# One loop for edge counting, normalisation and the first transform of a graph network

### What does this kernel compute?

```python
edge_index = jnp.stack([src, dst])                 # sorted by dst
h = jnp.maximum(_layernorm(x, axis=-1), 0.0)
# block 0: twice
h = x @ W
deg = jax.ops.segment_sum(jnp.ones_like(dst, dtype=h.dtype), dst, num_segments=n_nodes)  # with self-loops
dinv = jnp.where(deg > 0, jax.lax.rsqrt(deg), 0.0)
norm = dinv[src] * dinv[dst]
msgs = h[src] * norm[:, None]
out = jax.ops.segment_sum(msgs, dst, num_segments=n_nodes) + b
# block 1 also needs the count of edges by (relation, dst)
```

### Which lines change?

Layer-normalisation statistics come from ScalarE's row sums during the preparation. The loop over tiles now holds the counting of tile t, the turning and splitting of the normalised tile t, and the products of tile t-1. One-hots of four columns lie in four buffers; destination and relation of all four are compared in one instruction each. The transform's sums are evicted without scale, and a pass of its own multiplies by the inverse root of the degree and splits into two parts. The split of the first weights moves into the preparation. GpSimd copies four records at a time.

```diff
-        oh = h_flat[:, n_eq:n_eq + ohw].bitcast(BF16).rearrange("p (u n) -> p u n", u=2)
+        oh = raw_flat[:, 0:2 * ohw].bitcast(BF16).rearrange("p (u n) -> p u n", u=QUAD)
...
+        def first_turn(k):
+            return ps[:, 3 + k // 2, (k % 2) * P:(k % 2 + 1) * P]
+
+        def first_group(g):
+            return ps[:, 3 + g, 0:2 * P].rearrange("p (k n) -> p k n", k=2)
+
+        first_acc = ps[:, 6:8, 0:HF]
+        turn_blocks = ((3, 0, 4), (4, 4, 8), (5, 8, NT))
...
+            sp.wait_ge(x_ready, 16 * 4)
+            for t in range(NT):
+                if t >= 2:
+                    sp.wait_ge(LN.read, t - 1)
+                sp.dma_start(x_in[:, t % 2, :], x_state[t * P:(t + 1) * P, :]).then_inc(x_land[t % 2], 16)
+            sp.wait_ge(pre.rec_ready, 1)
+            sp.dma_start(h_act[:], x_state.rearrange("(t p) d -> p t d", p=P)).then_inc(LN.x, 16)
...
+            split_high(w_no["L0a"], 0, pre.const, 16)
+            for t in range(NT):
+                xt = x_in[:, t % 2, :]
+                act.wait_ge(x_land[t % 2], 16 * (t // 2 + 1))
+                act.activation(xw[:, 0, 0, 0:D], xt, ACT.Copy, scale=-1.0 / D, accum_out=x_mean[:, t:t + 1]).then_inc(LN.chain, 1)
+                act.wait_ge(LN.chain, t + 1)
+                act.activation(xw[:, 0, 1, 0:D], xt, ACT.Square, bias=x_mean[:, t:t + 1], accum_out=x_dev[:, t:t + 1])\
+                   .then_inc(LN.read, 1)
+            act.wait_ge(LN.read, NT)
+            act.activation(x_rstd, x_dev, ACT.Sqrt, bias=consts[:, 0:1], scale=1.0 / D).then_inc(LN.root, 1)
+            F = T["L0a"]
+
+            def evacuate(t):
+                q1 = act.value_load(ctl_quad[0:1, ds(t + 1, 1)], min_val=0, max_val=QMAX)
+                act.wait_ge(C.mm, q1 * QUAD + QUAD)
+                act.wait_ge(C.turned, 3 * t)
+                act.activation(adj_t, ps_flat[:, 0:NP], ACT.Copy, accum_out=deg[:, ds(t, 1)]).then_inc(C.evac, 1)
+
+            def first_relu(t):
+                act.activation(tile_rows(h_act, t), tile_rows(h_act, t), ACT.Relu, bias=x_shift[:, ds(t, 1)],
+                               scale=x_rstd[:, ds(t, 1)]).then_inc(LN.act, 1)
+
+            def first_high(t, busy):
+                for g in range(KG):
+                    act.wait_ge(F.turned, KG * t + (g + 1))
+                    if busy:
+                        act.wait_ge(F.mm, KG * t + (g + 1 - KG))
+                    act.activation(h_t[:, 0, 2 * g:2 * g + 2, :], first_group(g), ACT.Copy).then_inc(F.high, 1)
+
+            def raw_out(t):
+                act.wait_ge(F.mm, KG * t + KG)
+                act.activation(halves(tile_rows(h_act, t)), first_acc, ACT.Copy).then_inc(LN.raw, 1)
+
+            def turned_out(t):
+                for k, (bank, b0, b1) in enumerate(turn_blocks):
+                    act.wait_ge(C.turned, 3 * t + (k + 1))
+                    act.activation(adj[:, b0:b1, ds(t * P, P)], ps[:, bank, 0:(b1 - b0) * P].rearrange("p (s d) -> p s d", d=P),
+                                   ACT.Copy).then_inc(C.copied, 1)
+
             act.wait_ge(pre.tile_ctl, 2)
-            act.wait_ge(pre.const, 16)
-            with act.Fori(0, NT) as t:
-                q1 = act.value_load(ctl_quad[0:1, ds(t + 1, 1)], min_val=0, max_val=QMAX)
-                act.wait_ge(C.mm, q1 * QUAD + 2)
-                act.wait_ge(C.turned, t)
-                act.activation(adj_t, ps_flat[:, 0:NP], ACT.Copy, accum_out=deg[:, ds(t, 1)]).then_inc(C.evac, 1)
-                act.wait_ge(C.turned, t + 1)
-                act.activation(adj[:, :, ds(t * P, P)], ps_flat[:, 3 * 512:3 * 512 + NP].rearrange("p (s d) -> p s d", d=P),
-                               ACT.Copy).then_inc(C.copied, 1)
+            evacuate(0)
+            act.wait_ge(LN.x, 16)
+            act.wait_ge(LN.rstd, 1)
+            first_relu(0)
+            first_high(0, False)
+            act.wait_ge(pre.recs, 16)
+            turned_out(0)
+            for t in range(1, NT):
+                first_relu(t)
+            with act.Fori(1, NT) as t:
+                evacuate(t)
+                first_high(t, True)
+                raw_out(t - 1)
+                turned_out(t)
+            raw_out(NT - 1)
             act.wait_ge(C.evac, NT)
             act.activation(small[:, 7, 0:NT], deg[:], ACT.Sqrt).then_inc(C.root, 1)
-
-            split_high(w_no["L0a"], 0, C.evac, NT)
-            tile_pairs(act, lambda t, u, more, _: root_and_relu(LN, t, True))
-            transform("L0a")
+            act.wait_ge(C.dinv, 1)
+            with act.Fori(0, NT) as t:
+                act.activation(tile_rows(xw[:, 0, :, 0:D], t), tile_rows(h_act, t), ACT.Copy, scale=dinv[:, ds(t, 1)])\
+                   .then_inc(F.ohigh, 1)
...
             dve.tensor_copy(float_b, stage_b).then_inc(pre.floats, 1)
+            split_low(w_no["L0a"], 0)
             dve.wait_ge(pre.pe_step, 1)
...
-            link(dve.memset(self_hot[:, NP:NP + NR], 0.0))
+            dve.memset(zeros, 0.0).then_inc(C.self_hot, 1)
+            dve.wait_ge(LN.root, 1)
+            link(dve.reciprocal(x_rstd, x_rstd))
+            dve.tensor_tensor(x_shift, x_mean, x_rstd, ALU.mult).then_inc(LN.rstd, 1)
+            F = T["L0a"]
             with dve.Fori(0, NT) as t:
-
-                dve.wait_ge(C.turned, t)
-                dve.tensor_scalar(self_hot[:, 0:NP], iota_n[:], node_of[:, ds(t, 1)], None, ALU.is_equal)\
-                   .then_inc(C.self_hot, 1)
                 q0, q1, c0 = quads(dve, t)
                 with dve.Fori(q0, q1) as q:
-                    for k in range(QUAD):
+                    def source(k):
                         j = column(c0, q, q0, k)
-                        o = oh[:, k % 2]
-                        dve.wait_ge(C.mm, q * QUAD + (k + 1))
-                        dve.tensor_scalar(o[:, 0:P], iota_n[:, ds(t * P, P)], edge[:, 1, ds(j, 1)], None, ALU.is_equal)
-                        dve.tensor_scalar(o[:, P:P + NP], iota_n[:], edge[:, 0, ds(j, 1)], None, ALU.is_equal)
-                        dve.tensor_scalar(o[:, P + NP:ohw], iota_n[:, 0:NR], edge[:, 2, ds(j, 1)], None, ALU.is_equal)\
-                           .then_inc(C.hot, 1)
+                        return dve.tensor_scalar(oh[:, k, P:P + NP], iota_n[:], edge[:, 0, ds(j, 1)], None, ALU.is_equal)
+                    j = column(c0, q, q0, 0, ECP - QUAD)
+                    dve.wait_ge(C.mm, q * QUAD + 1)
+                    source(0)
+                    dve.wait_ge(C.mm, q * QUAD + QUAD)
+                    dve.tensor_tensor(oh[:, :, 0:P], iota_n[:, ds(t * P, P)].unsqueeze(1).broadcast_to([P, QUAD, P]),
+                                      edge[:, 1, ds(j, QUAD)].unsqueeze(2).broadcast_to([P, QUAD, P]), ALU.is_equal)
+                    dve.tensor_tensor(oh[:, :, P + NP:ohw], iota_n[:, 0:NR].unsqueeze(1).broadcast_to([P, QUAD, NR]),
+                                      edge[:, 2, ds(j, QUAD)].unsqueeze(2).broadcast_to([P, QUAD, NR]), ALU.is_equal)\
+                       .then_inc(C.hot, 1)
+                    for k in range(1, QUAD):
+                        source(k).then_inc(C.hot, 1)
+                dve.wait_ge(LN.act, t + 1)
+                dve.wait_ge(F.turned, KG * t)
+                dve.tensor_copy(rows[:, 2, :], tile_rows(h_act, t)).then_inc(F.copied, 1)
                 dve.wait_ge(C.evac, t + 1)
                 inv = tile_rows(inv_cnt, t)
                 dve.tensor_scalar(inv, ps_flat[:, NP:NP + NR], 1.0, None, ALU.max).then_inc(C.chain, 1)
                 dve.wait_ge(C.chain, t + 1)
                 dve.sem_inc(turn_taken, 1)
                 dve.reciprocal(inv, inv).then_inc(C.inv, 1)
+                for g in range(KG):
+                    dve.wait_ge(F.high, KG * t + (g + 1))
+                    dve.tensor_tensor(h_t[:, 1, 2 * g:2 * g + 2, :], first_group(g), h_t[:, 0, 2 * g:2 * g + 2, :].bitcast(F32),
+                                      ALU.subtract).then_inc(F.low, 1)
 
             dve.wait_ge(C.root, 1)
             dve.tensor_reduce(small[:, 6, 0:1], deg[:], AX.X, ALU.max).then_inc(C.deg_max, 1)
+            dve.reciprocal(dinv[:], small[:, 7, 0:NT]).then_inc(C.dinv, 1)
             dve.wait_ge(C.deg_turned, 1)
             dve.tensor_reduce(small[0:1, 5, 0:1], ps[0:1, 7, 0:P], AX.X, ALU.max).then_inc(C.deg_max, 1)
             dve.wait_ge(C.deg_max, 2)
             dve.tensor_scalar(ctl_low[:], small[0:1, 5, 0:1], float(HIGH_EXACT), None, ALU.is_gt).then_inc(C.low_ctl, 1)
-            dve.reciprocal(dinv[:], small[:, 7, 0:NT]).then_inc(C.dinv, 1)
-            split_low(w_no["L0a"], 0)
-
-            def first_norm(t, u, more, _):
-                dve.wait_ge(x_land[u], x_count("", t, u))
-                normalize(LN, t, rows[:, 1 + u, :], 2 * t)
-            tile_pairs(dve, first_norm)
-            dve.wait_ge(LN.act, NT)
-            transform("L0a")
+            dve.sem_inc(F.ofree, 2)
+            with dve.Fori(0, NT) as t:
+                dve.wait_ge(F.ohigh, t + 1)
```

(109 more changed lines are left out.)

### What does the profiler show before the change?

How to read it: one execution, slowest core, us unless ns; L and a number is a source line. 1 busy time by engine, 2 the same in 40 slices (tenths; PEclk the granted TensorE clock), 3 DMA queues, 4 the chain that set the end, 5 groups by cost and what they waited for, 6 DMA issues and landing times.

```text
span 3033.2 us, 53789 instructions
## 1 busy us (share of the span) xinstructions
PE 2610.2 (86%) x14502; PEld 2412.2 (80%) x14503; DVE 1604.6 (53%) x3058; ACT 1118.5 (37%) x1925; POOL 857.5 (28%) x1207
## 2 busy tenths in 40 slices
PE   0766478986999999999999999788878898988799
PEld 0222178975999999999999999766768797978799
DVE  7765543356333344333444333388764677587634
ACT  0011223222444444444444444355532245446521
POOL 1666610001555555555555555300000000000000
PEclk9987689997999999999999999899999998989899
DMA  3000110124555545555455544488750201011102
GB/s 110 1 1 1 34 58 0 37 78 153 191 175 176 176 172 195 188 177 176 175 178 196 184 173 175 151 290 271 242 178 11 94 11 37 11 42 43 61 11 93
DMA packets 115450, 358.09 MB, mean 118 GB/s; under 512 B 22237, under 2 KB 22705, under 8 KB 115345
## 3 DMA queue, kind: packets, MB, share of 16 engines
q1 hardware_dynamic: 76945, 220.40, 21.2%
q0 software_dynamic: 38464, 137.17, 13.0%
HBM read 267.97 MB, written 93.37 MB: 119 GB/s over the span
## 4 chain that ended last, share of the span: by engine, by line
PE 76%; DVE 10%; ACT 4%; issue 4%; DMA 2%; DVEq 2%; POOL 1%; ACTq 0%; SPq 0%; POOLq 0%
PE ps L1284 51%; PE ps L1339 12%; PE ps L1275 5%; PE ps L1391 4%; PE ps L1452 3%; DMA land<-messages 1%; DVE h_act L1130 1%; DVE h_act L942 1%; ACT land L736 1%; PE ps L1397 1%; DVE w_a L865 1%; DVEq L1128 1%; DVE land L996 1%; DVE land L955 1%; DVE xw L1242 0%
## 5 line engine op out<-in xcount | busy, mean ns | idle before, releaser
L1284 PE MATMUL ps<-w_a,h_t 128*128 128x384 f32 x5580 | 1025.4, 340 | 2.3 <-DVE h_t L871 1.3
L1284 PEld LDWEIGHTS ps<-w_a,h_t 128*128 128x128 f32 x5580 | 975.2, 190 | 6.6 <-DVE h_t L871 4.0
L1339 PE MATMUL ps<-xw,agg_w 128*128 128x384 f32 x2800 | 528.7, 351 | 78.3 <-DVE agg_w L967 47.0
L1339 PEld LDWEIGHTS ps<-xw,agg_w 128*128 128x128 f32 x2800 | 516.8, 198 | 87.2 <-issue 77.4
L1189 DVE TENSOR_TENSOR h_t<-ps,h_t 128x256 fp32r<-128x256 f32 x516 | 218.7, 424 | 678.1 <-ACT h_t L799 678.1
L1284 PE MATMUL ps<-xw,h_t 128*128 128x384 f32 x3132 | 577.3, 341 | 0.0
L1284 PEld LDWEIGHTS ps<-xw,h_t 128*128 128x128 f32 x3132 | 549.0, 188 | 0.0
L799 ACT ACTIVATE h_t<-ps 128x256 fp32r<-128x256 f32 x516 | 198.4, 384 | 669.1 <-PE ps L1284 545.8
L1275 PE MATMUL ps<-ident,land 128*128 128x128 f32 x1458 | 206.9, 280 | 129.7 <-DVE land L878 70.8
L645 POOL DMA_INDIRECT messages<-land,rec_stage x172 | 200.3, 1164 | 349.3 <-ACT land L793 349.3
L1275 PEld LDWEIGHTS ps<-ident,land 128*128 128x128 f32 x1458 | 177.3, 144 | 143.8 <-issue 57.8
(11 more groups left out here) (195 smaller groups left out, 2192.4 us busy)
## 6 DMA issues: line engine op xcount, KB each, us to landing
land<-in_L_gnn_W_rel SPq DMA_DIRECT2D x68, 1152.0 KB, 6.4
land<-messages SPq DMA_DIRECT2D x92, 768.0 KB, 5.4
land<-x_state SPq DMA_DIRECT2D x50, 384.0 KB, 3.1
land<-in_L_gnn_W SPq DMA_DIRECT2D x10, 1152.0 KB, 5.5
x_state<-land SPq DMA_DIRECT2D x30, 384.0 KB, 2.3
h_table<-h_act SPq DMA_DIRECT2D x10, 384.0 KB, 2.3
x_state<-in_x SPq DMA_DIRECT2D x1, 3750.0 KB, 13.7
out<-land SPq DMA_DIRECT2D x9, 384.0 KB
```

Of the source, the lines that this page charges most:

```text
L1284: ins = pe.matmul(acc(h), h_t[:, a, k, :], w[:, b, k, h * HF:(h + 1) * HF], start=(k == 0 and a == 0 and b == 0), stop=(stop and k == KB - ...
L1339: ins = pe.matmul(ps[:, 2 + 2 * u + h, 0:wide], agg_w[:, a, b, :], xw[:, c, b, h * HF:h * HF + wide], start=first, stop=last, skip_group_c ...
```

### How long did it take before?

| what | value |
|---|---|
| median of 3 runs | 3046.98 us (3041.97 to 3050.47) |
| the profiled execution | 3035.31 us, span 3033.2 us |
| TensorE (PE) busy | 2610.2 us, 86% |
| VectorE (DVE) busy | 1604.6 us, 53% |
| ScalarE (ACT) busy | 1118.5 us, 37% |
| GpSimd (POOL) busy | 857.5 us, 28% |

### What was expected?

The prediction took VectorE's compares to bound the counting loop, with normalisation and transform standing behind it. Its terms, 32 + 34 + 41 + 8 - 10 - 18 = 87 us won, gave 2958 us, range 2915 to 3000 us.

### Faster or slower?

The edit saved 2.6% of the run time.

The changed kernel takes 2961.57 us (2959.66 to 2966.96) against 3044.47 us for the kernel before in the same runs, a ratio of 0.9738 (95% interval 0.9725 to 0.9752), 83 us less. The profiled execution has a span of 2958.1 us.

The account below looks back on a forecast made before the run.

Parts of the forecast that it names:

- the prediction's second term: Normalisation ahead of the transform: its 33.5 us move under the preparation and the first tile, 34 us won in the sum.
- What bounds counting: Counting loop: three compares cost VectorE 1.07 us a column, so 4.1 to 4.3 us a group of four.
- Grouping, 32 us predicted: Counting loop: grouped destination and relation compares bring a group to 3.4 us, 46 x 0.7 = 32 us won.
- Normalisation and weight split, 34 + 8 - 10 us predicted: Before aggregation: normalisation hidden, 34 us won; first weights' split off the path, 8 won; longer preparation, 10 lost.
- The transform between the tiles, 41 us predicted, less 18 us for the new end: Transform's 71 us move into boundaries, 12 us instead of 9: 41 won; last tile's products and scaling pass lose 18.
- The way to the other side: Counting loop: grouped wait keeps TensorE's clock low, group about 6 us, 92 us more, 3080 us; slower given 0.04.

### Why was the prediction right in sum and wrong in its parts?

The prediction was 2958 us, on a sum of 87 us won (87 off the 3046.98 us of the kernel before is 2960); 2961.57 us was measured, 83 us won. The main cause of the gain is what the prediction's second term said: the normalisation and the split of the first weights left the path. Moved alone into the kernel before, these two took it from 3042 to 2997 us, 45 us of the 83. Grouping the one-hots in four buffers won 18.5 us alone, and moving the transform into the loop lost 6. These three leave some 25 us of the 83 without a run of their own; in the traces some 15 us of that are shorter boundaries, as told below. A boundary is the time from a tile's last counting product to the next tile's first, and counting is the rest of the loop. Point by point:

- **What bounds counting.** The prediction added the durations of a column's three compares to 1.07 us and called VectorE the limit. That step is wrong. VectorE starts such a column every 0.77 us when it waits for nothing. In the kernel before it took 1.00 us a column at the high clock because there were only two buffers, and it waited for TensorE after each pair. (The 12 groups of the first tile were also misread: it has 52 columns, 13 groups.) Four buffers alone, with the same compares, took the kernel before from 3042 to 2985 us. The durations overlap: 0.54 us compares are followed 0.46 us later. The Trainium skill, "Perfetto Trace Analysis", section "Summary: the profiler window per engine type", says that VectorE's reported window runs until the write is acknowledged; a window that overlaps the next instruction agrees with that.
- **Grouping, 32 us predicted.** Counting fell by 22 us, and grouping with its four buffers put into the kernel before won 18.5 us. The group was sized at 3.4 us and takes 3.56 us where the clock is high: the two compares take 0.69 + 0.29 us instead of 0.8, and TensorE stands 1.38 us in each group. But the gain is the buffers', not the grouping's: with four buffers the kernel before counts in 143 us column by column and in 168 us grouped. Grouped compares over two columns, which wait for two columns of the previous group instead of four, made the changed kernel 15 us faster; with GpSimd's scatter one by one, compares column by column made it 26 us faster (2917.7 against 2943.5 us).
- **Normalisation and weight split, 34 + 8 - 10 us predicted.** The mechanism held; the size was off to the safe side: 45 us instead of 32. The end of the stretch, from the last counting product to the aggregation, fell by 41.5 us, as predicted. The preparation grew by 5 us, not 10, since the first half of the weights had landed by 9.7 us. The boundaries lost 10 us that were not predicted, as the ten table loads of 1.28 us went with ScalarE's early use.
- **The transform between the tiles, 41 us predicted, less 18 us for the new end.** This step failed. With the transform left as a stage behind the loop and all else as changed, the kernel took 2955.6 us instead of 2961.6 us. The boundary came out near the predicted 12 us (nine took 113 us, the eight with products 13.0 us each), but the comparison was with 9 us, the old boundary. The new loop's boundary without products is 6.3 us, so the products of a tile, 6.5 us, hide almost nothing. Without them the nine boundaries are 56 us shorter, and the end is 52 us longer. At that end the scaling pass is not what costs: it runs beside the load of the next weights, 10.07 us, which is on the chain of waits.
- **What the prediction did not price.** First, the boundaries got shorter by themselves: 8.7 us in the kernel before, 6.3 us in the changed one without the products, nine times. The ten table loads are one part, seen with the normalisation alone moved (7.5 us). For the rest the traces show two candidates, which no run isolates: the compare of a tile's self-loops is gone, which waited for the turned tile (VectorE's first one-hot came 4.4 us after its last reciprocal in the boundary looked at, now 2.5 us), and the ten turns took 1.28 us at a granted clock of 1.00, up to 2.40 us before at 0.51. Second, GpSimd's scatter of four records in a row looked free, as GpSimd is off the path. Putting it back one by one made the changed kernel 18 us faster by the medians (10 us in the traces), and 43 us faster with the one-hots column by column. GpSimd has 0% of the chain of waits; it slowed the loop from outside it.
- **The way to the other side** was that TensorE's clock would stay at its lower level because of the gap in each group. It did not: the granted clock over the loop, a mix of the two levels, was 0.91 of full after and 0.82 before. Only the first group of most tiles, in four tiles the second too, ran slowly, with 3.2 to 4.2 us of products instead of 2.2 us.

So terms too low (normalisation, the boundaries by themselves) and terms too high (grouping, transform) met, and an unpriced cost stood against them: the sum held by cancellation, which is luck. What stops the engines under the scatter of four is not settled. With the grouped one-hots the runs show that most of its cost needs the products in the loop as well: without them the same scatter cost 3 us (2955.6 against 2952.7 us; 4 us in the traces), and none of the waits without a releaser stood there. That the loop's size matters is only argued. Whether moving the transform in wins once the scatter is one by one stays open: it is 9 us ahead by the medians (2943.5 against 2952.7 us) and 3 us behind in the traces at the start of the aggregation.

### What carries over to other kernels?

Read an engine's pace from start to start, in a stretch where it waits for nothing, and not from the sum of durations; where that pace is faster than the loop, look at the number of buffers before making instructions fewer. Work moved between iterations is won only against a wait that stands there: compare it with the new boundary without the work, not with the old one. Batching work on an engine off the path is no free part of a change, so isolate it too.

### What did the runs show of the hardware?

With GpSimd's scatters one by one, a copy and a wait between them, the loop that holds counting and products showed no wait without a releaser; with four in a row, 0.30 us apart, VectorE, ScalarE and TensorE stopped for 2 to 6 us at a time. The Trainium skill, "SBUF — State Buffer", section "SBUF: two separate sides", says that GpSimd and some VectorE instructions shut each other out of a shared pair of ports for a whole instruction. The rows here do not show that as the cause: one stop of VectorE, 5.41 us, went on over several scatters of about 1 us and the gaps between them; in the kernels with one-hots column by column the source compare took 0.553 us with the scatter of four and 0.545 us with single scatter; and ScalarE stood 19 us in waits without a releaser in the changed kernel, and in none with single scatter. The two instruction queues moved one transfer each in the loop of the changed kernel with either scatter, so no reload of code is seen either.

Ten tiles cost ten loads of ScalarE's table, 1.28 us each, in the kernel before, where the loop held ScalarE's first function; in the changed kernel, and with the normalisation alone moved, functions ran ahead of the loop and it held no load.
